# Recurrent cell: the last 192 columns of each gate as two sets of 96 columns, in eight rows instead of four

## What was changed

The stationary h tile is widened with zero columns, from 6 to 14 for each of its four blocks. The last 192 columns of each gate are no longer streamed as 192 into four rows. They are streamed as two sets (`side`) of 96: with a stationary operand of eight columns, four of which are zero, side 0 adds to rows 0 to 3 and side 1 to rows 4 to 7 of the same 96 PSUM columns. W_hh's rows are ordered anew on the host, so that the 96 columns of a side are three quarters of block 2 or of block 3 of the units. The fourth quarters of both lie in the first 320 columns. The copy by VectorE is of 96 columns, and one `turn_pair` turns 32 columns for both blocks, with 8 columns of a wider `gsel`.

```diff
@@ -1396,6 +1396,7 @@
 
 
 GATE_SLOT = (0, 1, 3, 2)
+FIRST_COLS = 320
 
 
 def stage_input_gates(nc, xt, wih_in, bias_a_in, bias_b_in, xg):
@@ -1498,20 +1499,21 @@
     UN = 2
     LOOPS = (N - 1) // UN
     AHEAD = 2
-    FIRST = 5 * 64
+    FIRST, LAST = FIRST_COLS, (D - FIRST_COLS) // 2
+    LEAD = 6
     assert 1 + LOOPS * UN == N
     with ExitStack() as ctx:
         def sb(name, shape, dt=F32):
             return ctx.enter_context(nc.sbuf_tensor(name, shape, dt))
         xgb = sb("xg_buf", [128, UN, 2, CELLS * 8])
         xg0 = sb("xg_first", [128, 16])
-        hpair = sb("h_pair", [128, KC, 6], F16)
+        hpair = sb("h_pair", [128, KC, 2 * LEAD + 2], F16)
         hcur = sb("h_now", [128, KC])
 
         act = sb("gates_and_c", [128, 20])
         ccur = act[:, 16:20]
         parts = sb("input_and_forget_part", [128, 2 * KC])
-        gsb = sb("gate_rows", [128, D])
+        gsb = sb("gate_rows", [128, FIRST + LAST])
         ok, tc = sb("out_gate", [128, KC]), sb("tanh_c", [128, KC])
         wgated = sb("wsel_out_gate", [128, KC, PAIRS])
         xcol = sb("xsel_now", [128, UN])
@@ -1557,9 +1559,9 @@
 
                     v.wait_ge(S["tanh_c"], k + 1)
                     nc.vector.tensor_tensor(hcur[:], ok[:], tc[:], ALU.mult).then_inc(S["h_made"], 1)
-                    nc.vector.tensor_tensor(hpair[:, :, 2], ok[:], tc[:], ALU.mult).then_inc(S["h_made"], 1)
+                    nc.vector.tensor_tensor(hpair[:, :, LEAD], ok[:], tc[:], ALU.mult).then_inc(S["h_made"], 1)
                     v.wait_ge(S["h_made"], k * 2 + 2)
-                    nc.vector.tensor_tensor(hpair[:, :, 3], hcur[:], hpair[:, :, 2], ALU.subtract).then_inc(S["hp_ready"], 1)
+                    nc.vector.tensor_tensor(hpair[:, :, LEAD + 1], hcur[:], hpair[:, :, LEAD], ALU.subtract).then_inc(S["hp_ready"], 1)
 
                 def choose(k):
 
@@ -1571,7 +1573,7 @@
                     v.wait_ge(S["kept"], k * 2)
                     v.sem_inc(S["seen_v"], 1)
                     v.wait_ge(S["rows_last"], k)
-                    nc.vector.tensor_copy(gsb[:, FIRST:D], psb[:, 0:D - FIRST]).then_inc(S["evac_v"], 1)
+                    nc.vector.tensor_copy(gsb[:, FIRST:], psb[:, 0:LAST]).then_inc(S["evac_v"], 1)
                     cell(k)
 
                 cell(0)
@@ -1667,17 +1669,22 @@
                             m = nc.tensor.matmul(psl[0:1, 0:PAIRS], tc[:, c:c + 1], wgated[:, c, :], start=False, stop=(c == KC - 1), skip_group_check=True)
                         m.then_inc(S["logits"], 1)
 
-                        def products(e, part, c, out, lo, hi):
+                        def first(e, part, c):
 
                             for j in range(4):
                                 at = e * CELL_COLS + (part * KC + c) * GATES + j * D
-                                m = nc.tensor.matmul(out[32 * j:32 * j + 4, :], hpair[:, c, 2 - 2 * part:6 - 2 * part], whh[:, at + lo:at + hi],
+                                m = nc.tensor.matmul(psg[32 * j:32 * j + 4, e * BANK:e * BANK + FIRST], hpair[:, c, LEAD - 2 * part:LEAD - 2 * part + 4], whh[:, at:at + FIRST],
                                                      start=(part == 0 and c == 0), stop=(part == 1 and c == KC - 1), skip_group_check=True)
                             return m
 
-                        def first(e, part, c):
-
-                            return products(e, part, c, psg[:, e * BANK:e * BANK + FIRST], 0, FIRST)
+                        def last(e, side, part, c):
+
+                            lead = LEAD - 4 * side - 2 * part
+                            for j in range(4):
+                                at = e * CELL_COLS + (part * KC + c) * GATES + j * D + FIRST + side * LAST
+                                m = nc.tensor.matmul(psb[32 * j:32 * j + 8, 0:LAST], hpair[:, c, lead:lead + 8], whh[:, at:at + LAST],
+                                                     start=(side == 0 and part == 0 and c == 0), stop=(side == 1 and part == 1 and c == KC - 1), skip_group_check=True)
+                            return m
 
                         pe.wait_ge(S["hp_ready"], k)
                         for c in range(AHEAD):
@@ -1693,9 +1700,10 @@
                                     if (part, c) >= (0, AHEAD):
                                         m = first(e, part, c)
                             m.then_inc(S["rows_first"], 1)
-                            for part in range(2):
-                                for c in range(KC):
-                                    m = products(e, part, c, psb[:, 0:D - FIRST], FIRST, D)
+                            for side in range(2):
+                                for part in range(2):
+                                    for c in range(KC):
+                                        m = last(e, side, part, c)
                             m.then_inc(S["rows_last"], 1)
                             for j in range(4):
                                 m = nc.tensor.matmul(psc[32 * j:32 * j + 32, 0:16], ident[:, 32 * j:32 * j + 32], xgb[:, q, :, e * 8:(e + 1) * 8], start=True, stop=False, skip_group_check=True)
@@ -1712,19 +1720,25 @@
                             with pe.Else():
                                 recurrent(0)
 
-                        def turn(c, quarters=range(4)):
-
-                            for j in quarters:
-                                m = nc.tensor.matmul(psc[32 * j:32 * j + 32, c:16:4], gsb[:, c * 128 + 32 * j:c * 128 + 32 * j + 32], gsel[:], start=False, stop=(c == KC - 1), skip_group_check=True)
-                            return m
+                        def turn(c, j, at):
+
+                            nc.tensor.matmul(psc[32 * j:32 * j + 32, c:16:4], gsb[:, at:at + 32], gsel[:, 0:4], start=False, stop=(c >= 2), skip_group_check=True)
+
+                        def turn_pair(j):
+
+                            return nc.tensor.matmul(psc[32 * j:32 * j + 32, 0:16].rearrange("p (s c) -> p c s", c=KC)[:, 2:4, :], gsb[:, FIRST + 32 * j:FIRST + 32 * j + 32], gsel[:, 4:12],
+                                                    start=False, stop=True, skip_group_check=True)
 
                         pe.wait_ge(S["evac_a"], k)
-                        turn(0)
-                        turn(1)
-                        turn(2, (0, 1))
+                        for c in range(2):
+                            for j in range(4):
+                                turn(c, j, c * 128 + j * 32)
+                        for c in range(2, 4):
+                            turn(c, 3, 256 + (c - 2) * 32)
                         pe.wait_ge(S["evac_v"], k)
-                        turn(2, (2, 3))
-                        turn(3).then_inc(S["gates"], 1)
+                        for j in range(3):
+                            m = turn_pair(j)
+                        m.then_inc(S["gates"], 1)
 
 
 def stage_hist_out(nc, hist, ident, x):
@@ -1753,7 +1767,7 @@
     with ExitStack() as ctx:
         def sb(name, shape):
             return ctx.enter_context(nc.sbuf_tensor(name, shape, F32))
-        wcell, bsel, gsel = sb("l_wcell", [128, 2 * KC, CELLS]), sb("l_bsel", [CELLS, 1]), sb("l_gsel", [128, 4])
+        wcell, bsel, gsel = sb("l_wcell", [128, 2 * KC, CELLS]), sb("l_bsel", [CELLS, 1]), sb("l_gsel", [128, 12])
         wsel, pairs = sb("l_wsel", [128, 2 * KC, PAIRS]), sb("l_pairs", [128, PAIRS])
         hist = sb("l_hist", [128, N, KC])
         xt = hist[:].rearrange("p n c -> p (n c)").rearrange("p (c n) -> p c n", c=KC)
@@ -2102,7 +2116,9 @@
     a["L0_ffn_b1T"] = i["L0_ffn_b1"].T
     a["L1_ffn_b3T"] = i["L1_ffn_b3"].reshape(KC, 128).T
 
-    a["whh_t"] = i["L2_ffn_W_hh"].transpose(2, 0, 1).reshape(KC, 128, CELLS, GATES).transpose(1, 2, 0, 3).reshape(128, -1)
+    units = np.arange(D).reshape(KC, 128)
+    units = np.concatenate([units[0], units[1], units[2, 96:], units[3, 96:], units[2, :96], units[3, :96]])
+    a["whh_t"] = i["L2_ffn_W_hh"].reshape(CELLS, 4, D, D)[:, :, units].transpose(3, 0, 1, 2).reshape(KC, 128, CELLS, GATES).transpose(1, 2, 0, 3).reshape(128, -1)
     a["wih_t"] = i["L2_ffn_W_ih"].transpose(0, 2, 1)
     for k, n in (("bih_t", "L2_ffn_b_ih"), ("bhh_t", "L2_ffn_b_hh")):
 
@@ -2122,11 +2138,12 @@
                 pairs[e, e, o], pairs[o, e, o] = PAIR_SCALE, -PAIR_SCALE
             pairs[CELLS, e, o] = float(o <= e)
     a["pairs"] = pairs.reshape(128, PAIRS)
-    gsel = np.zeros((128, 4), np.float32)
+    gsel = np.zeros((128, 12), np.float32)
     for j in range(4):
         half = 1.0 if j == 2 else 0.5
-        gsel[32 * j:32 * j + 2, GATE_SLOT[j]] = half * 2.0 ** -17
-        gsel[32 * j + 2:32 * j + 4, GATE_SLOT[j]] = half * 2.0 ** -28
+        for row, col in ((0, 0), (0, 4), (4, 8)):
+            gsel[32 * j + row:32 * j + row + 2, col + GATE_SLOT[j]] = half * 2.0 ** -17
+            gsel[32 * j + row + 2:32 * j + row + 4, col + GATE_SLOT[j]] = half * 2.0 ** -28
     a["gsel"] = gsel
     return {k: c(v) for k, v in a.items()}
```

## The program it belongs to

```python
def _lstm_activate(gates, c):
    i, f, g, o = jnp.split(gates, 4, axis=-1)
    c_new = jax.nn.sigmoid(f) * c + jax.nn.sigmoid(i) * jnp.tanh(g)
    h_new = jax.nn.sigmoid(o) * jnp.tanh(c_new)
    return (h_new, c_new)
def step(carry, x_t):
    h, c = carry
    sel_in = jnp.concatenate([h, c, x_t], axis=-1)
    logits = sel_in @ W_sel.T + b_sel
    onehot = jax.nn.one_hot(jnp.argmax(logits, axis=-1), Sx, dtype=x_t.dtype)
    g_all = jnp.einsum('bi,sgi->bsg', x_t, W_ih) + jnp.einsum('bh,sgh->bsg', h, W_hh) + b_ih + b_hh
    g = jnp.einsum('bsg,bs->bg', g_all, onehot)
    h2, c2 = _lstm_activate(g, c)
    return ((h2, c2), h2)
```

## Where the time went without the edit

| | |
|---|---|
| median of 3 runs | 7357.7 us (7352.11 to 7358.36) |
| profiled execution | 7362.16 us, span 7360.4 us |
| TensorE busy (whole span) | 82%, weight loads 54% |
| VectorE, ScalarE busy | 35%, 23% |
| granted TensorE clock, 4100 to 7100 us | 0.99 |
| TensorE busy, same stretch of 3000 us | 2379.62 us |
| products of the first 320 columns | x34944, mean 299 ns |
| products of the last 192 columns | x19968, mean 246 ns |

### Profiler output for the unedited kernel

The page is one execution under the profiler, slowest core; times in us unless marked ns, Lnnn a source line. Parts: engine busy times, 40 slices in busy tenths (PEclk is TensorE's granted clock), DMA queues, the critical chain, the costliest instruction groups (busy, mean ns, idle before and its releaser), DMA issues. The chain is left out here.

```text
span 7360.4 us, 485992 instructions
## 1 busy us (share of the span) xinstructions
PE 6012.4 (82%) x209195; PEld 3960.1 (54%) x209195; DVE 2570.8 (35%) x11980; ACT 1697.4 (23%) x8390; POOL 891.7 (12%) x2042
## 2 busy tenths in 40 slices
PE   7857999999999999997888888888888888888731
PEld 5524555555555555554786666666666666666510
DVE  5324444444444211111332222222222222222267
ACT  0122333333333333332001111111111111111111
POOL 0011111111111881000000000000000000000000
PEclk9978999999999999998999999999999999999965
DMA  1011111111111110000221111111111111111100
GB/s 46 0 49 33 33 33 33 33 33 33 33 33 34 43 41 4 0 0 14 109 96 7 7 7 7 7 7 7 7 7 7 7 7 7 7 7 7 20 13 7
DMA packets 753961, 162.32 MB, mean 22 GB/s; under 512 B 700137, under 2 KB 716941, under 8 KB 753892
## 3 DMA queue, kind: packets, MB, share of 16 engines
q1 hardware_dynamic: 702564, 86.79, 7.9%
q0 software_dynamic: 47872, 54.13, 2.7%
q10 hardware_dynamic: 3456, 20.48, 0.7%
HBM read 132.90 MB, written 28.16 MB: 22 GB/s over the span
## 5 line engine op out<-in xcount | busy, mean ns | idle before, releaser
L1674 PE MATMUL ps_rows<-whh,h_pair 128*4 128x320 f16 x34944 | 1305.7, 299 | 86.3 <-issue 2.1
L1073 PE MATMUL ode_busy<-ode_busy_x,ode_busy_w 128*32 128x384 f16 (+2 forms) x17216 | 1115.6, 326 | 22.6 <-issue 14.3
L1674 PEld LDWEIGHTS ps_rows<-whh,h_pair 128*4 128x4 f16 x34944 | 736.2, 84 | 512.0 <-DVE h_pair L1562 157.0
L1574 DVE COPY gate_rows<-ps_rows_last 128x192 f32<-128x192 f32 x624 | 222.9, 357 | 1712.0 <-PE ps_rows_last L1674 1712.0
L1067 PEld LDWEIGHTS ode_psa<-ode_a,ode_w2t 128*32 128x32 f32 x19968 | 422.0, 109 | 710.2 <-ACT ode_a L1176 564.1
L1186 DVE SCALAR_TENSOR_TENSOR ode_part<-ode_b 128x1 f32<-128x1 f32 x624 | 111.0, 178 | 1609.1 <-ACT ode_b L1178 1609.1
L1609 ACT COPY gate_rows<-ps_rows 128x320 f32<-128x320 f32 x624 | 265.4, 425 | 1676.9 <-PE ps_rows L1674 1676.9
L1178 ACT ACTIVATE ode_b<-ode_psa 128x1 f32<-128x1 f32 x2496 | 427.1, 171 | 879.7 <-PE ode_psa L1067 879.7
L1067 PE MATMUL ode_psa<-ode_a,ode_w2t 128*32 128x1 f32 x19968 | 607.6, 180 | 1.7 <-issue 1.2
L1084 PE MATMUL ode_pso<-whh 125*32 125x170 f32 (+3 forms) x9600 | 565.0, 311 | 25.9 <-issue 25.8
L1674 PE MATMUL ps_rows_last<-whh,h_pair 128*4 128x192 f16 x19968 | 522.1, 246 | 0.0
(11 more groups left out here) (494 smaller groups left out, 9719.8 us busy)
## 6 DMA issues: line engine op xcount, KB each, us to landing
xg_buf<-xg_scratch SPq DMA_DIRECT2D x1248, 16.0 KB, 2.0
split_raw<-in_whh_t SPq DMA_DIRECT2D x64, 256.0 KB, 2.6
ig_w<-in_wih_t SPq DMA_DIRECT2D x8, 2048.0 KB, 11.6
xg_scratch<-ig_out ACTq DMA_DIRECT2D x16, 832.0 KB, 3.6
xg_scratch<-ig_out ACTq DMA_DIRECT2D x8, 836.0 KB, 3.4
whh<-h_scratch SPq DMA_DIRECT2D x105, 62.5 KB, 2.2
h_scratch<-mlp_h SPq DMA_DIRECT2D x40, 125.0 KB, 2.3
whh<-up_scratch,whh POOLq DMA_INDIRECT x208, 5.5
```

Of the source, the lines that this page charges most:

```text
L1073: nc.tensor.matmul(ps_busy[32 * j:32 * j + 32, 0:cols], busy_w[:, 32 * j:32 * j + 32], busy_x[:, 0:cols], start=True, stop=True, skip_grou ...
L1574: nc.vector.tensor_copy(gsb[:, FIRST:D], psb[:, 0:D - FIRST]).then_inc(S["evac_v"], 1)
L1674: m = nc.tensor.matmul(out[32 * j:32 * j + 4, :], hpair[:, c, 2 - 2 * part:6 - 2 * part], whh[:, at + lo:at + hi], start=(part == 0 and c ...
```

## On the chip

New time over old: 1.772, so slower.

The changed kernel takes 13035.25 us (median of 8 runs, 13006.87 to 13071.18) against 7357.83 us before, a ratio of 1.772 with a 95% interval of 1.7699 to 1.7742. A time 1.1% lower was forecast; it is 77% higher.

What follows compares the result with a forecast made beforehand. The serial chain of last products, VectorE's copy, turns and ScalarE's tanh was taken to bound each step; 0.10 + 0.06 - 0.02 = 0.14 us a step, 87 us in 624 steps, gave 7271, stated as 7275 us, between 7250 and 7440.

Steps and rivals of the forecast that it cites:

- The chain of last products, copy, turns and tanh: End of each step: these run serially and set the step's 4.90 us, so time saved in the copy shortens the step.
- The clock was taken as full: TensorE's last products: 80 ns of streaming a round at full clock, against 81 ns measured.
- VectorE's copy of 96 columns instead of 192 saves 0.10 us: VectorE's copy after the last products: at 1.03 ns a column, 96 columns fewer save about 0.10 us a step.
- Eight more rounds of four products cost 0.02 us: TensorE's last products: 16 rounds instead of 8, an estimated 1 to 3 ns lost per round, about 0.02 us.
- The rival: TensorE's last products: issued only every 16 ns, they take 1.02 us instead of 0.65; 7490 us; slower had chance 0.27.
- Three turns instead of six save 0.06 us: TensorE's turns behind the copy: six records fewer at 10.4 ns from start to start save about 0.06 us a step.
- the ten turns ahead of them: TensorE's turns on ScalarE's copy of the first 320 columns: unchanged and ended before the turns behind VectorE's copy.
- The sum of 0.14 us a step: Whole step: 0.10 + 0.06 - 0.02 = 0.14 us saved, 87 us in 624 steps.

Runs made afterwards that it cites:

- one of 1621 instructions: Kernel before with 60 never-executed products per step added in an untaken branch: 7372.06 us; also moved by 51 products executed once ahead of the loop: 10707.95 us.
- one of 1741: Kernel before with 90 never-executed products per step added in an untaken branch: 10693.95 us; also moved by 88 products executed once ahead of the loop: 7370.82 us.

## Afterwards

### Why the prediction was wrong

The main cause is instruction supply. The change raises TensorE's loop from about 1377 to 1865 instructions by count, since 32 more products per step stand in each of four branches of two steps. The loop then touches eight blocks of 256 instructions and much of it is fetched again in each of its 312 passes: 2835 instruction packets and 46.45 MB instead of 43 and 0.70 MB. With the work of the kernel before left as it was, and only never-executed products added up to the same loop size, the kernel took 13311.58 us, which is the whole loss (the kernel before took 7356.62 us beside it). With the changed products kept and one of the four branches removed (set 2 used in place of set 3), so that the loop fits, it took 7307.81 us, less than the kernel before. And the place of the loop decides as well: one of 1621 instructions took 7372.06 us, and 10707.95 us when moved by 102 instructions.

Point by point:

- **The chain of last products, copy, turns and tanh sets the end of the step: right for the kernel before, and the step that failed is what stood on it.** The sum counted only executed operations. It put the supply of instructions at nothing, without a reason: TensorE was to find them as quickly as before. The diff's other effect, 488 more instructions in a loop, had no term. In the changed kernel TensorE waited 7.5 us a step for issue, against 0.11 before.
- **The clock was taken as full.** It was 1.00 in the cell before and 0.59 after, where TensorE stands idle for issue in each pass. Of the 9.18 us added per step, 6.63 are TensorE's idle time and 2.55 are busy time. Nearly all of the 2.55 goes with the lower clock: with the same products in three branches, at clock 0.99, TensorE was busy 4.02 us a step, against 3.95 before and 6.50 in the changed kernel. The kernel with unexecuted code has 0.60, with unchanged work.
- **VectorE's copy of 96 columns instead of 192 saves 0.10 us: right.** It went from 357 to 257 ns.
- **Eight more rounds of four products cost 0.02 us: right.** At full clock 64 products of 96 columns take 0.68 us, 10.6 ns each, against 0.65 us for the 32 of 192; from the first of them to the start of the copy it is 0.90 against 0.88 us. The rival, that such products can be issued only every 16 ns and the time becomes 7490 us, was not what happened, and was far too small. Its 16 ns does not follow from its reason either: two records of 10.4 ns are 20.8 ns, which would have given about 7680 us.
- **Three turns instead of six save 0.06 us: mis-sized.** From the copy's end to ScalarE the kernel with three branches saved 0.02 us on average. The turns themselves gave what was forecast: their records start within 66 ns instead of 123. But the prediction had the ten turns ahead of them unchanged and long done, and that failed. Before, their last record started 0.35 us ahead of the copy's end. With the changed products it started 0.06 us ahead of it in 216 of 412 steps, and 0.15 us behind it in the other 196, in which a pause of 0.16 us stands within the ten. Part of the lateness is in the diff: the last two of the ten write the same 32 rows as each other, and their four records start 32 ns apart one after another. What makes the pause is not shown; that the 64 short products use up the instructions that TensorE had ready is a guess.
- **The sum of 0.14 us a step** was 0.08 us with the loop small enough, 49 us and not 87. This needs one of the four weight sets left out, so it is no time of the whole computation.
- **The range of 7250 to 7440 us** ended below its own rival's 7490 us, and had only one price for failure, a slower rate of issue. It had no place for a limit that is crossed at once.

The Trainium skill, "Advanced Engine Details and Errata", ISA Cache, gives TensorE 128 KB of instruction cache in lines of 16 KB, 256 instructions. The trace agrees on the line: 16.4 KB a packet. By 128 KB there would be room for eight lines; measured, loops touching seven stayed and loops touching eight did not. "Runtime: NRT & Kernel Launch" of the Trainium skill, Instruction fetch mechanics, says that fetching runs ahead in sequence while the current block executes. A block that has to be free for what is fetched ahead would make it seven, but that is argued, and no run here shows which block is dropped.

### What to carry to other kernels

Before adding instructions to a loop, count all of it, untaken branches and unrolled copies as well, and see how many blocks of 256 it touches: here loops touching seven took at most 16 us more than the kernel before, and loops touching eight took 3300 to 6000 us more over 312 passes. The instruction queue's packet count on the page tells at a glance whether a loop is being refetched (43 to 45 against 1439 to 2835 here). Where the loop is near the limit, moving its start can decide: one of 1621 instructions stalled when moved by 102, and one of 1741 stopped stalling when moved by 176. A loop of 1865 spans more than seven blocks wherever it begins and must be shortened.

### What was not expected of the hardware

- Code that never runs can cost as much as code that does, if it stands inside a loop: 13311.58 us with products that are never executed, against 13035.25 us with the changed ones.
- The price of refetching in the changed kernel: with 8.9 packets a pass TensorE waited 15 us a pass for issue (2 x 7.5), 1.7 us a packet.
- Just over the limit (a loop of 1621 instructions that was moved, one of 1741 in place) there were 1439 packets, (1439 - 44) / 312 = 4.5 a pass, half of the 8.9 at 1865 instructions, although all three touch eight blocks. The half comes from pairs of passes: nine packets on average come in two passes, and one step in four runs at the 4.9 us of the kernel before. By count these two loops reach 42 and 60 instructions into their eighth block and the one of 1865 reaches 184; whether that makes the difference is open.
- 64 fp16 products of 96 columns, each with its own weight load of eight columns, run at 10.6 ns each across the four groups of 32 rows: 0.68 us, against 0.65 us for 32 products of 192 columns.
- The records of small fp32 matmuls start 6 to 7 ns apart when they write different groups of 32 rows, and 32 ns apart when one group gets several in a row (5009.92, 5009.95, 5009.99, 5010.02, 5010.05 us in the kernel with three branches). So ten turns of which four write one group end later than ten that are spread evenly.
